# Another order of the prologue in a Mamba block: convolutions, in_proj of the fifth pair, statistics of the second group

**Profile.** The page is one execution under the profiler, slowest core; times in us unless marked ns, Lnnn a source line. Parts: engine busy times, 40 slices in busy tenths (PEclk is TensorE's granted clock), DMA queues, the critical chain, the costliest instruction groups (busy, mean ns, idle before and its releaser), DMA issues.

```text
span 3517.1 us, 63452 instructions
## 1 busy us (share of the span) xinstructions
PE 2977.8 (85%) x19444; PEld 1912.8 (54%) x19444; DVE 3356.7 (95%) x2589; ACT 2913.9 (83%) x6446; POOL 3304.7 (94%) x1667
## 2 busy tenths in 40 slices
PE   8688888888888888888888888888888888888877
PEld 4355555555555555555555555555555555555544
DVE  0899999999999999999999999999999999999998
ACT  4788888888888888888888888888888888878775
POOL 0899999999999999999999999999999999999997
PEclk9889999999999998999999999999999999999888
DMA  8655565555565556555556556556556555555532
GB/s 250 202 166 167 175 187 159 178 172 174 173 178 170 175 167 181 169 175 176 172 167 183 165 175 181 164 168 180 170 172 181 173 167 174 177 155 173 158 118 72
DMA packets 279756, 601.45 MB, mean 171 GB/s; under 512 B 29089, under 2 KB 96033, under 8 KB 279426
## 3 DMA queue, kind: packets, MB, share of 16 engines
q1 hardware_dynamic: 279426, 597.34, 56.7%
HBM read 477.96 MB, written 119.28 MB: 170 GB/s over the span
## 4 chain that ended last, share of the span: by engine, by line
POOL 42%; issue 38%; DVE 13%; PE 2%; ACT 2%; POOLq 1%; DMA 1%; SPq 0%; DVEq 0%; ACTq 0%
POOL h L1192 27%; POOL dbu L1201 7%; DVE h L1062 5%; POOL dtx L1217 4%; POOL dbu_third L1210 4%; DVE ps_dbu L1043 3%; DVE h L1093 2%; DVE h L1081 2%; ACT dec L844 1%; POOLq L250 1%; DVE h L1078 1%; PE ps_zo L571 0%; DMA xsh<-xs_rows 0%; DMA xs_rows<-xs 0%; POOL dtx L1226 0%
## 5 line engine op out<-in xcount | busy, mean ns | idle before, releaser
L1192 POOL TENSOR_TENSOR h<-h,c_bc 128x1024 f32<-128x1024 f32 x1022 | 2402.7, 2360 | 93.0 <-DVE h L1062 77.9
L844 ACT ACTIVATE dec<-rep,a_neg 128x256 f32<-128x256 f32 x2816 | 1193.1, 495 | 213.7 <-DVE h L1062 210.6
L1062 DVE TENSOR_TENSOR_SCAN h<-dec,ps_dbu 128x1024 f32<-128x1024 f32 x512 | 1169.3, 2284 | 14.6 <-ACT dec L844 1.3
L559 PE MATMUL ps_sum<-h,fold 128*32 128x256 f32 x8192 | 687.3, 409 | 482.4 <-POOL h L1192 477.8
L1043 DVE TENSOR_TENSOR ps_dbu<-rep,ps_b 128x1024 f32<-128x1024 f32 (+1 forms) x768 | 875.0, 1139 | 26.5
L873 ACT ACTIVATE ps_dbu<-rep,a_neg 128x256 f32<-128x256 f32 x1024 | 446.1, 468 | 241.4 <-DVE h L1081 209.5
L559 PEld LDWEIGHTS ps_sum<-h,fold 128*32 128x32 f32 x8192 | 164.9, 110 | 867.7 <-POOL h L1192 747.4
L539 PE MATMUL ps_zo<-xz,w_in 128*128 128x256 f32 x2048 | 634.6, 464 | 1.7 <-issue 1.5
L1201 POOL TENSOR_TENSOR dbu<-rep,b_bc 128x1024 f32<-128x1024 f32 x256 | 604.6, 2362 | 0.0
L1093 DVE TENSOR_TENSOR_SCAN h<-ps_dbu,dbu 128x512 f32<-128x512 f32 x512 | 593.6, 1201 | 3.4 <-ACT ps_dbu L873 2.9
L539 PEld LDWEIGHTS ps_zo<-xz,w_in 128*128 128x128 f32 x2048 | 453.4, 233 | 185.8 <-issue 114.7
(11 more groups left out here) (130 smaller groups left out, 2618.1 us busy)
## 6 DMA issues: line engine op xcount, KB each, us to landing
rep<-dtx_rows SPq DMA_DIRECT2D x512, 512.0 KB, 4.6
dtx_rows<-dtx SPq DMA_DIRECT2D x256, 256.0 KB, 4.9
xs_rows<-xs SPq DMA_DIRECT2D x128, 262.0 KB, 2.3
xsh<-xs_rows SPq DMA_DIRECT2D x128, 262.0 KB, 3.5
xsh<-xs_rows SPq DMA_DIRECT2D x128, 261.5 KB, 4.3
xsh<-xs_rows SPq DMA_DIRECT2D x128, 261.0 KB, 5.1
xsh<-xs_rows SPq DMA_DIRECT2D x128, 260.5 KB, 5.8
x_ln<-x SPq DMA_DIRECT2D x32, 512.0 KB, 6.7
```

Source lines behind the costliest of these rows:

```text
L559: last = nc.tensor.matmul(ps_y[j * CB:(j + 1) * CB, a * T:(a + 1) * T], fold[:, :], h[:, i % NH, j, :], start=False, stop=(n == QN - 1))
L844: last = nc.scalar.activation(dec[:, n, j, :], rep[:, k, 0, j, :], ACT.Exp, scale=a_neg[:, 2 * m + k, j, n:n + 1])
L1062: v.tensor_tensor_scan(h[:, n, :, :].rearrange("p c t -> p (c t)"), dec[:, n, :, :].rearrange("p c t -> p (c t)"), ps_dbu[:, :], 0.0, ALU. ...
L1192: nc.gpsimd.tensor_tensor(hb, hb, c_bc[:, par, n, :][:, None, :].to_broadcast([P, NB, T]), ALU.mult).then_inc(s_hc, 1)
```

**Old kernel.**

| quantity | before |
|---|---|
| median of 3 runs | 3519.07 us (3517.42 to 3520.11) |
| the profiled execution's own time | 3518.98 us |
| span in the profile | 3517.1 us |
| busy: PE / DVE / ACT / POOL | 85% / 95% / 83% / 94% of the span |
| DMA, mean over the span | 171 GB/s |
| start of the first scan | 92.84 us after the span's start |

**Reference program.**

```python
# x: (64, 128, 512), c: (64, 1024), all float32; D=512, DI=1024, N=16, DT_RANK=64, D_CONV=4
ada = einsum('bc,ec->be', silu(c), ada_w) + ada_b
shift, scale, gate = split(ada, 3, axis=1)
xn = layernorm(x, ln_g, ln_b) * (1.0 + scale[:, None, :]) + shift[:, None, :]
x_in, z = split(einsum('bsd,ed->bse', xn, in_proj_w), 2, axis=-1)
u = silu(causal_conv(x_in, conv_w, taps=4) + conv_b)        # per channel
dt_r, B, C = split(einsum('bsd,ed->bse', u, x_proj_w), [64, 80], axis=-1)
dt = softplus(einsum('bsr,dr->bsd', dt_r, dt_proj_w) + dt_proj_b)
# for each step t:
#   h = h * exp(dt_t * A) + (dt_t * u_t) * B_t ;  y_t = sum_n h * C_t
y = (ys + u * D_param) * silu(z)
out = x + gate[:, None, :] * einsum('bsd,ed->bse', y, out_proj_w)
```

**Change tried.** The diff reorders four lists. On TensorE the convolution of pair 1 moves right behind that of pair 0, ahead of the transposes of the second group; `whole_in(1, 1, 0)` (in_proj of the fifth pair, M = 4) moves from between the convolutions to behind `spread_b`; `dt_proj(0, 0, 1)` moves ahead of `convolve(1, 1, 0)`. In the DMA queue the shifted loads of pair 2 go ahead of the store of pair 3, and the store and the shifted loads of the fifth pair go behind the stores of dt: the loads now stand behind `spread(0, 0, 0, 0, ...)`, `load_b` and `load_c`. ScalarE's list follows, and the waits on semaphores are adapted. Two waits of `dt_proj` and `x_proj` in the first group now ask for the first group alone.

```diff
 # SyncE, fill
+                load_shifted(0, 0, 2)
                 store_conv_input(0, 0, 3)
-                load_shifted(0, 0, 2)
                 load_shifted(0, 0, 3)
                 load_x(2)
-                store_conv_input(1, 1, 0)
                 store_c(0, 0)
-                load_shifted(1, 1, 0)
                 store_dtx(0, 0, 0, 1)
                 store_dtx(0, 0, 0, 0)
-                store_conv_input(1, 1, 1)
+                store_conv_input(1, 1, 0)
                 spread(0, 0, 0, 0, 0)
                 spread(0, 0, 0, 0, 1)
                 load_b(0, 0)
                 load_c(0, 0)
+                load_shifted(1, 1, 0)
+                store_conv_input(1, 1, 1)
                 spread(0, 0, 0, 1, 0)
                 spread(0, 0, 0, 1, 1)
                 load_shifted(1, 1, 1)
 # TensorE, in_proj_x
-                if m == 1 and a == 0:
+                if m == (0 if isinstance(g, int) and g == 1 else 1) and a == 0:
                     need(pe, s_xd, g)
 # TensorE, convolve
-                need(pe, s_dt, min(M - 3, 2) if isinstance(M, int) and M < NP + 3 else all_of(M - 4, NP * G))
+                need(pe, s_dt, (0 if M < NP else 2) if isinstance(M, int) and M < NP + 3 else all_of(M - 4, NP * G))
 # TensorE, x_proj
-                    need(pe, s_xs, all_of(NP * g + 5, NP * G))
+                    need(pe, s_xs, NP if begins(g) else all_of(NP * g + 5, NP * G))
 # TensorE, dt_proj
-                need(pe, s_u, 2 * (M + 4) if isinstance(M, int) and M < 2 else all_of(2 * (M + 5), NC * G))
+                need(pe, s_u, NC if isinstance(M, int) and M < 2 else all_of(2 * (M + 5), NC * G))
 # TensorE, fill
                 convolve(0, 0, 0)
+                convolve(0, 0, 1)
                 transposes(1, 0)
                 transpose_gate()
+                convolve(0, 0, 2)
                 transposes(1, 1)
-                convolve(0, 0, 1)
-                whole_in(1, 1, 0)
-                convolve(0, 0, 2)
                 convolve(0, 0, 3)
                 x_proj(0, 0, 0)
                 x_proj(0, 0, 1)
                 dt_proj(0, 0, 0)
                 spread_b(0, 0, 0)
                 spread_b(0, 0, 1)
+                whole_in(1, 1, 0)
                 whole_in(1, 1, 1)
+                dt_proj(0, 0, 1)
                 convolve(1, 1, 0)
                 whole_in(1, 1, 2)
-                dt_proj(0, 0, 1)
 # ScalarE, fill
+                conv_input(0, 0, 3)
                 normalize(1)
-                conv_input(0, 0, 3)
+                keep_for_z(0, 0)
+                nc.scalar.preload_act_table_set("silu_and_others")
+                silu_u(0, 0, 0)
+                silu_u(0, 0, 1)
                 act.wait_ge(s_ada_mm, 2)
                 ada_row(2)
-                nc.scalar.preload_act_table_set("silu_and_others")
-                keep_for_z(0, 0)
-                silu_u(0, 0, 0)
                 modulate(1, 0)
+                silu_u(0, 0, 2)
                 modulate(1, 1)
-                silu_u(0, 0, 1)
-                conv_input(1, 1, 0)
-                silu_u(0, 0, 2)
                 silu_u(0, 0, 3)
                 nc.scalar.preload_act_table_set("natural_log_exp_and_others")
                 xdbl_out(0, 0)
                 softplus(0, 0, 0)
+                conv_input(1, 1, 0)
                 conv_input(1, 1, 1)
+                softplus(0, 0, 1)
                 nc.scalar.preload_act_table_set("silu_and_others")
                 silu_u(1, 1, 0)
                 nc.scalar.preload_act_table_set("natural_log_exp_and_others")
                 conv_input(1, 1, 2)
-                softplus(0, 0, 1)
                 mean_of(2)
                 for n in (0, 1, 2):
                     decays(0, 0, 0, 0, n)
```

**After the run.** Change in run time: +0.47%.

| quantity | before | after |
|---|---|---|
| median of 6 runs | 3518.24 us (five runs 3516.10 to 3520.11, one 10014.56) | 3534.16 us (3532.45 to 3536.37) |
| ratio, with its 95% interval | | 1.0047 (1.0033 to 1.0061) |
| the profiled execution's own time | 3518.98 us | 3534.03 us |
| span in the profile | 3517.1 us | 3532.2 us |
| busy: DVE / POOL | 3356.7 / 3304.7 us | 3356.7 / 3304.7 us |

The one run of 10014.56 us is in the median of six (3517.42 us without it) but not in the ratio, which is of the fast runs.

What follows compares the result with a forecast made beforehand. VectorE, busy 95% of the span from the first scan on, was taken as the bound. That scan some 11 us later, at 103 to 105 us, with about 0.5 us of a later wait regained, gave 3530 us (3522 to 3536).

Steps and rivals of the forecast that it cites:

- The change counts by how far it moves the first scan: VectorE from the first scan on: busy 95% of the span, so the shift of that scan, at 92.84 us before, counts.
- dt, and with it the first spread, comes about 2 us earlier: Opening, up to the first spread: dt and that spread come about 2 us earlier, near 81.2 instead of 83.23 us.
- The copies land some 4 us behind C: DMA queue: C lands near 90.2 us, the fifth pair's 1 MB of shifted copies some 4 us later, near 94.3.
- From the convolution to the first scan it takes 9 to 11 us: Fifth pair's convolution to first scan: 10.8 us before, 9 without the second softplus, up to 11 with slower in_proj.
- Of VectorE's later wait for the third decays, 4.74 us, about 0.5 comes back: VectorE, after the first scan: about 0.5 us of the 4.74 us wait for the third decays is regained.
- The other side, copies landing 5 us after their first issue and the 4.74 us wait gone,: Copies near 88.5 us, scan only about 4.5 us later, wait gone: about 3519 us; chance of within 0.2% was 0.16.

**Why the prediction was right.**

The main cause: the shifted copies of the fifth pair, about 1 MB, came late, because their load was moved in the DMA queue behind the spreads, B and C. The pair's convolution started at 98.14 instead of 82.00 us, 16.1 us later, and the first decays stand behind that pair's silu on ScalarE; so the first scan, which sets the end, started 15.54 us later. Of the 16.1 us, 11.7 are the load's later issue (86.65 instead of 74.96 us, since the spreads, issued at 84.05, now stand ahead of it on SyncE's list). The other 4.4 are the time from that issue to the convolution, 11.5 instead of 7.0 us, with 1.8 MB issued ahead. Moving the one line of that load alone, in the kernel before, made 3536.07 us of 3518.68; putting the fifth pair's in_proj, store and load back early in the changed kernel gave 3518.72 us.

What is not shown is how much the late in_proj would cost alone. In the changed kernel the fifth pair's in_proj starts at 78.33 instead of 59.42 us, and the store of its result is issued at 82.71 and lands 2.1 us later, so the load could not go before about 84.8 us in any order. With the 7.0 us of the kernel before, the convolution would start near 91.8 us, some 10 us late (an estimate from these rows). The forecast counted this move only as a gain; its cost stayed hidden behind the order of the DMAs, which is later still.

The forecast was 3530 us (3522 to 3536) by the order of the DMAs: copies behind C, then the convolution, ScalarE's decays and the first scan. Measured are 3534.16 us. The mechanism was right, and the number was not saved by errors that cancel: dt (2.8 us), the copies' landing (1.1) and VectorE's later wait (0.4) all missed towards the slow side. The first scan, forecast at 103 to 105 us, came at 108.38. Point by point:

- **The change counts by how far it moves the first scan.** Right: the scan moved by 15.54 us, the span by 15.1, with the busy times of VectorE and GpSimd unchanged to 0.1 us.
- **dt, and with it the first spread, comes about 2 us earlier.** Wrong, and the largest mis-sized term: the first spread was issued at 84.05 us, 0.8 later than before (83.23). The gain was looked for in the second convolution, which did end at 56.4 instead of 59.5 us. But the store of pair 3 now stood behind the shifted loads of pair 2 in the queue; it was issued at 51.93 and took 7.1 us to land (3.3 in the kernel before), so the loads of pair 3 waited until 59.07 us. With that store put ahead again (3531.40 us) the first spread was issued at 81.77 us, close to the forecast 81.2. The rest was lost on TensorE, below.
- **The copies land some 4 us behind C.** The convolution started 5.1 us behind C. The forecast scaled the 9.0 us of 1.8 MB to the 1 MB of copies and took off a latency that no row shows; without it the same scaling gives 5.2 us. With the 2.8 us of dt this makes the copies 98.14 instead of 94.3 us, nearly all of the forecast's shortfall in the first scan.
- **From the convolution to the first scan it takes 9 to 11 us.** 10.24 us. The in_proj in between took 4.46 us; the 5.09 us that the upper bound used did not stand right after a long wait, as the forecast had it, but behind transposes and a convolution that followed one.
- **Of VectorE's later wait for the third decays, 4.74 us, about 0.5 comes back.** 0.08 us came back (4.66).
- **The other side, copies landing 5 us after their first issue and the 4.74 us wait gone,** did not happen: the convolution began 11.5 us after that first issue, and the wait stayed.

That ScalarE's order is the link between the late copies and the scan was shown by moving the first decays ahead of that silu in the changed kernel, which took 3525.77 us: the scan started at 92.33 us with the copies as late as ever, and 8.4 us came back; the rest went into a new 9.35 us wait before the last states' scan of the first unit.

TensorE's part can be read in the stretch from 52 to 69 us (window, its length, busy us of TensorE, its weight loads, VectorE, ScalarE and GpSimd, then granted clock, DMA share, GB/s), first before, then after:

```profile
52.00:69.00 17.00, 10.98 (x76) 6.69 (x75) 0.86 (x4) 9.41 (x20) 0.00 (x0) 0.80 0.81 194
```

```profile
52.00:69.00 17.00, 8.58 (x60) 3.80 (x60) 0.86 (x4) 8.11 (x19) 0.00 (x0) 0.55 0.76 174
```

The granted clock there fell from 0.80 to 0.55 of full (2.4 GHz), near its lower level (1.2 GHz), where the moved in_proj no longer filled the waits: TensorE did nothing for 4.69 us ahead of the last convolution. That convolution, at a granted clock of 0.50, took 1.94 instead of 1.07 us and x_proj, at 0.59, 6.18 instead of 5.35 (at 0.68). The Trainium skill, "TensorE: Matmul & The Clock Gate", section "Part 1: The HAM clock gate", states that activity is what releases the throttle; these rows agree. With the in_proj put back there, right ahead of that convolution, the convolution took 1.07 us and x_proj 3.67, both at 1.00.

**What to carry to other kernels.**

In a queue and on an engine that run their lists in order, a load can be no earlier than what stands ahead of it: first the waits of the items ahead of it on the issuing list (11.7 of the 16.1 us here went by before its issue), then the bytes ahead of it in the queue. Everything behind its consumer on an engine's list is late with it. Before moving a load behind the "urgent" ones, look at what stands behind its consumer on each engine; here the urgent decays did. And a step taken off the critical path of TensorE may have been what kept its clock up for the step that stays on it.

**What the runs showed of the hardware that I had not expected.**

The same DMAs (two spreads, B, C, 1.8 MB) let C land 9.0 us after the first spread's issue in the kernels before and after. With the order of the DMAs alone changed, where the shifted loads of two pairs and two more spreads were issued behind C within 7 us, it was 11.9 us (82.39 to 84.29 + 10.0); with the store of pair 3 put ahead it was 10.5 us (81.77 to 83.67 + 8.6). So the time to landing is not settled by the bytes ahead alone; what lengthens it was not tested.

And sixteen in_proj matmuls took 3.72 us at a granted clock of 1.00, 4.46 at 0.83, 5.09 at 0.72, 5.56 at 0.66 and 5.80 at 0.64 in these prologues. With the store of pair 3 put ahead in the changed kernel, a gain of 2.3 us in dt shrank to 1.4 us at the fifth pair's convolution and to 0.3 us at the first scan, the last 1.1 us in such an in_proj (5.56 instead of 4.46 us).
